# A four-layer graph network on eight cores: score-bank rotation, the opening of layer 1, row work in pairs, and two more mask steps on TensorE

**Trace summary.** The page is one execution under the profiler, slowest core; times in us unless marked ns, Lnnn a source line. Parts: engine busy times, 40 slices in busy tenths (PEclk is TensorE's granted clock), DMA queues, the critical chain, the costliest instruction groups (busy, mean ns, idle before and its releaser), DMA issues. The chain is left out here.

```text
span 217.0 us, 4945 instructions; the slowest of 8 cores (215.6 to 217.0 us)
## 1 busy us (share of the span) xinstructions
PE 186.9 (86%) x1709; PEld 126.2 (58%) x1731; DVE 172.2 (79%) x511; ACT 104.8 (48%) x161; POOL 127.2 (59%) x119
## 2 busy tenths in 40 slices
PE   6768889989999989888989989799998879787693
PEld 6435557658543436444546666556587766576683
DVE  2769994486699679778887887898998988999842
ACT  2175557433326544544555757221365734555461
POOL 3443465270643977878786599045488962038690
PEclk9999999999999999999999999999999999999999
DMA  4999200000111122100000000000000000000001
GB/s 120 250 328 309 40 0 3 3 2 0 33 44 42 44 52 53 37 0 3 3 2 3 0 3 3 0 0 3 2 0 0 3 0 0 6 0 0 24 27 48
DMA packets 8632, 8.08 MB, mean 37 GB/s; under 512 B 2208, under 2 KB 7584, under 8 KB 8608
## 3 DMA queue, kind: packets, MB, share of 16 engines
q1 hardware_dynamic: 8608, 7.76, 12.8%
HBM read 5.65 MB, written 0.52 MB: 28 GB/s over the span
## 5 line engine op out<-in xcount | busy, mean ns | idle before, releaser
L1431 POOL TENSOR_TENSOR p_lo<-p 128x1024 f16<-128x1024 f32 (+1 forms) x36 | 59.6, 1664 | 30.3 <-ACT p L938 30.1
L938 ACT ACTIVATE p<-bank 128x1024 f32<-128x1024 f32 (+1 forms) x48 | 42.2, 882 | 35.1 <-PE bank L663 22.4
L1469 POOL TENSOR_TENSOR p<-p,mask_t 128x512 f32<-128x512 f32 x28 | 32.3, 1180 | 15.7 <-DVE p L1310 15.3
L816 PE MATMUL bank<-v,adj_sb 128*128 128x129 f32 x256 | 35.5, 285 | 5.4 <-ACT adj_sb L968 4.7
L816 PEld LDWEIGHTS bank<-v,adj_sb 128*128 128x128 f32 x256 | 30.9, 191 | 9.8 <-issue 5.5
L1191 DVE CUSTOM_DVE_ANT_0 junk<-bank,mask_a 128x512 bf16<-128x512 f32 x40 | 26.4, 688 | 9.5 <-PE bank L619 8.8
L968 ACT ACTIVATE adj_sb<-p,s_col 128x512 f32<-128x512 f32 x32 | 23.1, 721 | 21.3 <-POOL p L1469 16.3
L1191 DVE CUSTOM_DVE_ANT_0 junk<-bank,mask_a,mx_half 128x512 bf16<-128x512 f32 x40 | 28.6, 748 | 3.4 <-PE bank L619 2.0
L1310 DVE SCALAR_TENSOR_TENSOR p<-adj_sb,s_fall,bank 128x512 f32<-128x512 f32 x28 | 19.8, 742 | 1.1 <-PE bank L799 1.1
L708 PEld LDWEIGHTS bank<-v,p 128*128 128x128 bf16 x256 | 16.4, 97 | 7.1 <-issue 4.8
L708 PE MATMUL bank<-v,p 128*128 128x66 f16 x256 | 18.4, 191 | 2.3 <-DVE p_lo L1197 0.7
(11 more groups left out here) (156 smaller groups left out, 366.7 us busy)
## 6 DMA issues: line engine op xcount, KB each, us to landing
adj_sb<-in_adj SPq DMA_DIRECT2D x8, 512.0 KB, 10.9
x_sb<-in_x SPq DMA_DIRECT2D x2, 256.0 KB, 4.0
st_k<-high SPq DMA_DIRECT2D x16, 32.0 KB, 1.8
st_q<-high SPq DMA_DIRECT2D x16, 32.0 KB, 1.9
out<-x_sb SPq DMA_DIRECT2D x4, 128.0 KB, 1.8
w_v<-in_v SPq DMA_DIRECT2D x4, 64.0 KB, 6.8
st_k<-low SPq DMA_DIRECT2D x8, 32.0 KB, 1.9
st_q<-low SPq DMA_DIRECT2D x8, 32.0 KB, 1.9
```

The lines of the kernel that those rows point to most:

```text
L816: last = pe.matmul(bank[:, bk, col:col + VW], p_gat[:, gat_step(layer, s) % P_PLACES, tile_cols(n)], values[:, kt], start=first, stop=(kt ...
L938: act.activation(p32[:, at, 0:width], flat, ACT.Exp, scale=scale).then_inc(exp_done, 1)
L1431: pool.tensor_tensor(p_lo[:, at, cols], p32[:, at, cols], p_hi[:, at, cols], ALU.subtract)\
L1469: pool.tensor_tensor(at, at, mask_t[:, kt, cols_of(hf)], ALU.add).then_inc(zm_pool, 1)
```

**Old kernel.**

- time, median of 3 runs: 220.06 us (219.21 to 220.63)
- the profiled execution's own time: 218.77 us
- its span, slowest of 8 cores: 217.0 us (cores 215.6 to 217.0)
- PE busy: 186.9 us (86%)
- PE weight loads busy: 126.2 us (58%)
- DVE busy: 172.2 us (79%)
- PE, value products of layers 2 and 3 (L816): 35.5 us in 32 steps, 1.11 us a step
- ACT busy: 104.8 us (48%)
- POOL busy: 127.2 us (59%)
- granted TensorE clock: 1.0 (0.998 to 1.0 by core)

**Computes.**

```python
def reference(x, adj, ...):                        # x (8, 1024, 128), adj (1024, 1024)
    h = relu(layernorm(x));  x = x + L0(h)
    h = relu(layernorm(x));  x = x + L1(h)
    h = relu(layernorm(x));  x = x + L2(h)
    h = relu(layernorm(x));  x = x + L3(h)
    return x

def L0(h, adj, Ws, Wt, Wc):                        # one head, scores of width 64
    e = (h @ Ws) @ (h @ Wt).T                      # 1024 x 1024
    return softmax(where(adj > 0, e, -9e15)) @ (h @ Wc)

def L1(h, adj, Wq, Wk, Wv, Wo, bo):                # 4 heads of width 32
    s = einsum('bhnd,bhmd->bhnm', Q, K) / sqrt(32)
    out = einsum('bhnm,bhmd->bhnd', softmax(where(adj != 0, s, -inf)), V)
    return merge_heads(out) @ Wo.T + bo

def L2(x, adj, W, a, node_weights, node_bias, gamma, beta):
    x = x * node_weights[:, None] + node_bias[:, None] + x
    h = layernorm(x @ W) * gamma + beta
    e = leaky_relu((h @ a1)[:, None] + (h @ a2)[None, :], 0.2)
    return elu(softmax(where(adj > 0, e, -9e15)) @ h + h)

def L3(h, adj, W, a):
    Wh = h @ W
    e = leaky_relu((Wh @ a1)[:, None] + (Wh @ a2)[None, :], 0.2)
    return softmax(where(adj > 0, e, -9e15)) @ Wh
```

**Change tried.** Layer 1: in its loop, a score item whose turn falls on the third rotating bank is no longer put into a step that opens a unit. In its opening, the first two score items come before the folding of the weights, and the low parts of queries and keys (QL) behind the normalised rows; the folding gets a bank of its own; the copies of high parts to the stacked operands no longer wait for the low parts. In layer 1's second half the rows are turned, rectified and projected to keys in two pairs of tiles; likewise in layers 2 and 3, where the statistics come in pairs too and the subtraction of the mean moves from VectorE to ScalarE. Layers 2 and 3: steps 8 and 9 get their mask from TensorE (FUSED); step 10's exponent goes ahead of the first division, and in layer 2 the exponent of step 15 ahead of the ELU; in layer 3 the spread of the second half's shifts comes one step later. The numbers of WARM products change, and layer 0's opening gets two more groups of them.

```diff
-ACT_ROWS = ((2, 0),)
+ACT_ROWS = ((2, 0), (2, 1), (3, 1))
+BY_PAIRS = ((1, 1), (2, 1), (3, 1))
+STATS_BY_PAIRS = ((2, 1), (3, 1))
 DVE_MASK = ()
 POOL_TILES = (2,)
-FUSED = (0, 1)
+FUSED = (0, 1, 8, 9)
...
-    put(*s1(0, 0, 1, 0), ("TURN", 1), ("MASK", 2), ("MASK", 3), *s1(0, 0, 3, 0), ("TURN", 3), ("SET1",))
-    put(*s1(0, 0, 0, 1), *s1(0, 0, 1, 1), *s1(0, 0, 2, 0), ("TURN", 2), *s1(0, 0, 3, 1), ("V", 0, 0), *s1(0, 0, 2, 1))
+    put(*s1(0, 0, 1, 0), ("TURN", 1), ("MASK", 2), ("MASK", 3), *s1(0, 0, 3, 0), ("WARM", 4, 7), ("TURN", 3), ("SET1",))
+    put(*s1(0, 0, 0, 1), *s1(0, 0, 1, 1), ("WARM", 2, 7), *s1(0, 0, 2, 0), ("TURN", 2), *s1(0, 0, 3, 1), ("V", 0, 0), *s1(0, 0, 2, 1))
...
-    put(("QK", 1, 1, 0), ("QK", 1, 0, 0), ("LN", 1, 1), ("QL", 1, 1, 0), ("QL", 1, 0, 0), ("V", 1, 0), ("FOLD",), ("WARM", 5, 4))
-    put(("NR", 1, 1), ("T", 1, 1), ("FOLD2",), ("BIAS", 0), *s1(1, 0, 0, 0), ("WARM", 2, 4), ("QK", 1, 1, 1), *s1(1, 0, 1, 0))
-    put(*s1(1, 0, 2, 0), *s1(1, 0, 3, 0), ("V", 1, 1), *s1(1, 0, 0, 1), *s1(1, 0, 1, 1), ("WARM", 3, 3), *s1(1, 0, 2, 1))
-    put(*s1(1, 0, 3, 1), ("WARM", 5, 3), ("M", 1, 0), ("QL", 1, 1, 1), ("VL", 1, 0), ("VL", 1, 1))
+    put(("QK", 1, 1, 0), ("QK", 1, 0, 0), ("LN", 1, 1), ("V", 1, 0), *s1(1, 0, 0, 0), *s1(1, 0, 1, 0), ("FOLD",), ("WARM", 5, 3), ("FOLD2",))
+    put(("NR", 1, 1), ("TP", 1, 1, 0), ("TP", 1, 1, 1), ("BIAS", 0), ("QL", 1, 1, 0), ("QL", 1, 0, 0))
+    put(("QK", 1, 1, 1), *s1(1, 0, 2, 0), *s1(1, 0, 3, 0), ("V", 1, 1), *s1(1, 0, 0, 1), *s1(1, 0, 1, 1), ("WARM", 3, 3), *s1(1, 0, 2, 1))
+    put(*s1(1, 0, 3, 1), ("WARM", 4, 3), ("M", 1, 0), ("QL", 1, 1, 1), ("VL", 1, 0), ("VL", 1, 1))
...
+            turn = sum(x[0] in ON_WORK_BANKS and x not in HELD_BANK for x in sched) % WK
+            if opens and s < steps - HT and waiting[0][0] == "S1" and turn == WK - 1:
+                break
...
-            put(("LN", 2, 1), ("WARM", 12), ("NR", 2, 1), ("T", 2, 1), ("WARM", 3), *g[0][0][2:], g[1][0][0], ("V", 2, 1))
+            put(("LN", 2, 1), ("WARM", 12), ("NR", 2, 1), ("TP", 2, 1, 0), ("TP", 2, 1, 1), ("WARM", 2), *g[0][0][2:], g[1][0][0],
+                ("VP", 1, 0), ("VP", 1, 1))
...
-            put(("T", 3, 1), ("SB", 3, 0), ("VC", 3, 0), *g[0][0][0:3], ("WARM", 2), ("SC", 3, 1), ("SV", 3, 1), ("WARM", 1))
-            put(("SB", 3, 1), ("SA", 3, 0), g[0][0][3], ("V", 3, 1), *g[0][1], ("WARM", 2), ("C", 3, 0), g[1][0][0])
+            put(("TP", 3, 1, 0), ("TP", 3, 1, 1), ("SB", 3, 0), ("VC", 3, 0), *g[0][0][0:3], ("WARM", 6), ("SC", 3, 1), ("SV", 3, 1), ("WARM", 2))
+            put(("SB", 3, 1), ("SA", 3, 0), g[0][0][3], ("V", 3, 1), *g[0][1], ("WARM", 5), ("C", 3, 0), g[1][0][0])
...
-        ahead[10] = [("DIV", layer, 0, 0), *exponent(10), ("DIV", layer, 0, 1), *exponent(11), *exponent(12)]
+        ahead[10] = [*exponent(10), ("DIV", layer, 0, 0), *exponent(11), ("DIV", layer, 0, 1), *exponent(12)]
         ahead[11] = [("POS", 0)] * (layer == 2) + exponent(13)
         ahead[12] = exponent(14)
-        ahead[13] = [("ELU", 0)] * (layer == 2) + exponent(15)
+        ahead[13] = exponent(15) + [("ELU", 0)] * (layer == 2)
...
-            if s == T:
-                put(("CB", layer, 1))
+            if s == (T if layer == 2 else T + 1):
+                put(("CM", layer, T), ("CB", layer, 1), ("CM", layer, T + 1))
...
+            stack_high(1, 0, 0)
+            stack_high(0, 0, 0)
+            stack_low(1, 0, 0)
+            stack_low(0, 0, 0)
+            stack_high(1, 1, 0)
+            stack(1, 0, 1)
+            stack_low(1, 1, 0)
+            stack(0, 0, 1)
+            stack(1, 1, 1)
...
+            def stack_high(i, hf, h):
+
+                sp.wait_ge(hi_ready, nth("QK", 1, i, hf))
+                rows, dst = slice(h * DH, (h + 1) * DH), (st_q, st_k)[i][h]
+                for n in (0, 1) if i == 0 else (0, 2):
+                    sp.dma_start(dst[n * DH:(n + 1) * DH, cols_of(hf)], high1[i][rows, cols_of(hf)])\
+                        .then_inc(st_in[i][h][hf], 16)
...
+            def transpose_pair(layer, hf, pair):
+                bk = take("TP", layer, hf, pair)
+                if (layer, pair) == (1, 1):
+                    pe.wait_ge(folded, 2)
+                for n in range(2):
+                    t = hf * HT + 2 * pair + n
+                    pe.wait_ge(ln_ready, HT * (nth("NR", layer, hf) - 1) + 2 * pair + n + 1)
+                    last = pe.transpose(bk[:, tile_cols(n)], hn[:, t], ident_f[:])
+                last.then_inc(wk_full, 1)
...
+            def project_pair(hf, pair):
+                bk = take("VP", hf, pair)
+                pe.wait_ge(h_ready, turned(2, hf, pair))
+                for n in range(2):
+                    last = pe.matmul(bk[:, tile_cols(n)], h_t[:, tile_cols(hf * HT + 2 * pair + n)], w_sb["v2"][:],
+                                     start=(n == 0), stop=(n == 1), skip_group_check=True)
+                last.then_inc(wk_full, 1)
...
+                if (i, hf) == (1, 1) and layer == 1:
+                    pe.wait_ge(qk_ready, nth("QL", 1, 1, 0))
+                    for pair in range(2):
+                        pe.wait_ge(h_ready, turned(1, 1, pair))
+                        at = slice(pair * 2 * P, (pair + 1) * 2 * P)
+                        last = pe.matmul(bk[:, at], weight[:], h_t[:, HALF + at.start:HALF + at.stop], start=(pair == 0),
+                                         stop=(pair == 1), skip_group_check=True)
+                    last.then_inc(wk_full, 1)
+                    return
...
-                act.wait_ge(var_ready, nth("LN", layer, hf))
                 for n in range(HT):
                     t = hf * HT + n
+                    if n % 2 == 0:
+                        act.wait_ge(var_ready, counted(layer, hf, n // 2 if (layer, hf) in STATS_BY_PAIRS else 1))
                     act.activation(hn[:, t], x_sb[:, t], ACT.Identity, bias=mean_var[:, hf, n, 0:1], scale=-1.0)\
                         .then_inc(ln_ready, 1)
...
+            def rectify_pair(layer, hf, pair):
+                bk = full("TP", layer, hf, pair)
+                at = hf * HALF + pair * 2 * P
+                act.activation(h_t[:, at:at + 2 * P], bk[:, 0:2 * P], ACT.Relu,
+                               scale=-1.0 if (layer, hf) in ACT_ROWS else 1.0).then_inc(h_ready, 1)
...
+                pairs = 2 if (layer, hf) in STATS_BY_PAIRS else 1
+                for pair in range(pairs):
+                    tiles = range(pair * 2, pair * 2 + 2) if pairs == 2 else range(HT)
+                    for n in tiles:
+                        last = dve.bn_stats(stats[:, hf, n], x_sb[:, hf * HT + n])
+                    last.then_inc(stat_s, 1)
+                    dve.wait_ge(stat_s, counted(layer, hf, pair if pairs == 2 else 1))
+                    for n in tiles:
+                        last = dve.bn_aggr(mean_var[:, hf, n], stats[:, hf, n])
+                    last.then_inc(var_ready, 1)
...
+            def gate_pair(hf, pair):
+
+                bk = full("VP", hf, pair)
+                dve.wait_ge(shift_ready, 1)
+                dve.wait_ge(folded, 1)
+                dve.wait_ge(gate_s, hf + 1)
+                for n in range(2):
+                    t = hf * HT + 2 * pair + n
```

More of the change, by code:

```diff
@@ L73 @@
              )
+ON_WORK_BANKS = ("FOLD", "T", "TP", "QK", "V", "VP", "TURN", "S1", "M", "OT", "WO", "SB", "SA", "SC", "FOLD2", "CM")
+HELD_BANK = {("FOLD",): 7, ("FOLD2",): 7, ("QK", 1, 1, 0): 4, ("QK", 0, 1, 0): 3, ("QK", 0, 1, 1): 4, ("T", 1, 0): 5, ("TP", 1, 1, 0): 3, ("TP", 1, 1, 1): 7, ("QK", 1, 1, 1): 4, ("V", 1, 0): 6,
+             ("V", 1, 1): 5, ("V", 0, 0): 5, ("QK", 0, 0, 1): 6,
+             ("SB", 2, 0): 4, ("SB", 2, 1): 7, ("SB", 3, 0): 4, ("SB", 3, 1): 7}
 def make_schedule():
@@ L217 @@
 SCHEDULE = make_schedule()
-ON_WORK_BANKS = ("FOLD", "T", "QK", "V", "TURN", "S1", "M", "OT", "WO", "SB", "SA", "SC", "FOLD2", "CM")
 WORK = [item for item in SCHEDULE if item[0] in ON_WORK_BANKS]
@@ L225, in nth, with turned, counted @@
     return [x for x in SCHEDULE if x[0] == item[0]].index(item) + 1
-HELD_BANK = {("QK", 0, 1, 0): 3, ("QK", 0, 1, 1): 4, ("T", 1, 0): 5, ("T", 1, 1): 3, ("QK", 1, 1, 1): 4, ("V", 1, 0): 6,
-             ("V", 1, 1): 5, ("V", 0, 0): 5, ("QK", 0, 0, 1): 6,
-             ("SB", 2, 0): 4, ("SB", 2, 1): 7, ("SB", 3, 0): 4, ("SB", 3, 1): 7}
+TURNED = [item for item in SCHEDULE if item[0] in ("T", "TP")]
+STATS = [item[1:] for item in SCHEDULE if item[0] == "LN"]
+def turned(layer, hf, pair=1):
+    return TURNED.index(("TP", layer, hf, pair) if (layer, hf) in BY_PAIRS else ("T", layer, hf)) + 1
+def counted(layer, hf, pair=1):
+    rows = STATS[:STATS.index((layer, hf)) + 1]
+    return sum(2 if x in STATS_BY_PAIRS else 1 for x in rows) - (1 - pair)
 ROTATED = [item for item in WORK if item not in HELD_BANK]
@@ L432, in wait_released @@
         def wait_released(eng, kind, *at):
-            if kind == "T":
-                eng.wait_ge(h_ready, nth(kind, *at))
```

(44 more changed lines are left out.)

**Effect.** The edit saved 0.74% of the run time.

The changed kernel takes 218.18 us, median of 20 executions (217.53 to 220.28), against 220.24 us for the kernel before in the same rounds (218.3 to 220.84). The ratio is 0.9926 with a 95% interval of 0.9906 to 0.9947: faster by 0.7%, about 1.6 us (1.2 to 2.1; the means differ by 1.66 us, the medians by 2.06 us). The forecast was 215.8 us. Executions in which the four cores of a die ran at a lower clock throughout are left out of every comparison; there are two, of 232 us, both of the kernel before with six unread products added.

The account below looks back on a forecast made before the run. No single engine was taken to bound the kernel, but chains between engines. Stage savings 1.0 + 0.5 + 1.2 + 1.5 + 0.9 = 5.1 us, cut to 4.3 us for new waits, gave 215.8 us, range 213.4 to 218.8.

Parts of the forecast that it names:

- new waits: Whole kernel: some of the 5.1 us sum is lost to waits appearing behind those removed, so 4.3 us is taken.
- The loop of layer 1: Layer 1's loop, neither TensorE nor VectorE full: passing the third bank by at a unit's opening saves 0.5 us in all.
- the way to the other side: Layer 1: passed-by score items pile up, maxima late, 9.7 us in 7 units, giving 225.2 us; slower by over 1%: 0.05.
- The opening of layer 2: Layer 2's start: subtraction leaves VectorE, values come in pairs, idle ahead of the gating shrinks; one chain, 1.2 us saved.
- The opening of layer 1: Layer 1's start: two scores in the root's wait and low parts behind the rows return 1.0 of 2.2 us VectorE idle.
- Late in layer 2: Layer 2's end: two fewer GpSimd masks and step 15 ahead let VectorE's ELU run nearly undisturbed, 1.5 us saved.
- Late in layer 3: Layer 3, GpSimd setting the pace: two masks fewer, 2.3 us, less step 10's late start and TensorE's pace, counted 0.9 us.
- The opening of layer 3: Layer 3's start: no gain, as turning the second half still stands ahead of the first spread.

**Why the forecast missed.**

The forecast was 4.3 us faster: a sum of 5.1 us of shorter stages, less something for new waits. Measured were 1.6 us. Shorter work is 0.5 us of it by the stages of the profiled executions (0.7 us by the median span of the cores that kept their clock, 216.2 against 215.5 us), and the rest was in no term. That the time of 218.18 us lies inside the forecast range of 213.4 to 218.8 us is luck: without the six unread products of layer 0's opening, to which the forecast gave no price, the changed kernel took 219.57 us, outside it.

**The main cause of the measured gain** is that TensorE keeps its full clock in layer 0's opening. In the kernel before, 25 of the 27 executions run beside the experiments had at least one core with a mean granted clock of 0.992 or less; those cores spanned 217.9 us against 216.2 us for the others (medians), and the time is that of the slowest of eight. In the changed kernel it is 5 of 20. The six unread products alone, added to the kernel before, brought 220.56 to 219.26 us, ratio 0.9947 (0.9928 to 0.9965). With them alone taken out of the changed kernel it took 219.57 instead of 218.18 us (1.4 us by these medians, 0.7 us by the ratios to the kernel before, 0.9958 and 0.9926, whose intervals overlap), and all 9 executions had such a core. In the trace of that kernel a core waits 1.97 us for a mask, and the clock then falls to half, 1.2 GHz, for the stretch from 18 to 20 us. The three slowed cores took 50.49 to 50.99 us for layer 0, the five others 48.92 to 49.50 us. The Trainium skill, TensorE: Matmul & The Clock Gate, section "What's actually happening", says that activity releases the throttle and idleness brings it back; the traces here agree, with the clock at 0.50 behind a stretch in which TensorE was busy for 0.44 of 2.00 us, and at 1.00 where it was busy for 1.89. They also show that idleness of this length does not always bring it: a core with a wait of 1.76 us kept its clock, and one with 1.70 us lost it, and why is open. The forecast had no term for it, because the profiled execution of the kernel before was one of the few without a slowed core: its clock row says 9 in all 40 slices and its cores say 0.998 to 1.0. The hint was in the times: that execution took 218.77 us, below all three timed ones (219.21 to 220.63).

**The loop of layer 1** was the step that failed most: forecast 0.5 us shorter, measured 1.55 us longer, a miss of 2.05 us. Two parts of the change did it, and neither is arithmetic.
- Holding back a score item at a unit's opening was taken for a saving. It moves the item behind the next step's products, and VectorE waits for it: with this rule alone taken out of the changed kernel the loop was 1.12 us shorter. The forecast did name this as the way to the other side, but at 9.7 us, nine times too large.
- The order of the copies was not in the forecast at all. SyncE issues one copy in 0.62 us, from 65 us on one behind the other, and the fourth unit waits for the last of its head's. The new order put one more copy behind the queue's wait, and the unit began 0.58 us later; with three copies moved ahead of the wait, and nothing else, the loop was 1.14 us shorter.

With that rule out and the copies moved, both together, the loop took 66.95 us and the kernel 216.49 us, ratio 0.9838 (0.98 to 0.9877).

**The opening of layer 2** was forecast at 1.2 us and gave 0.14 us. Turning the rows and making the values in pairs, and taking the subtraction from VectorE, did shorten the chain: the idle time ahead of the gating fell from 0.50 to 0.22 us. But they brought an addition of 8 columns on VectorE forward into a GpSimd operation of 1.26 us, and it took 0.90 instead of 0.17 us, ending with it. With GpSimd's operation moved away the stage gained a further 0.73 us. The Trainium skill, SBUF — State Buffer, section "SBUF: two separate sides", says that VectorE with two SBUF inputs and GpSimd hold a common port pair exclusively, the other blocking fully; 148.53 and 148.51 us, the ends of the two, agree with that. The remaining 0.3 us of the forecast was not traced further.

**The opening of layer 1** was forecast at 1.0 us and gave 0.46 us: right in kind, too large. Of VectorE's 2.23 us of idle time 0.5 us went away. The chain from the last normalised row to the first score on the new keys takes 2.15 us instead of 2.62 us, but the rows themselves begin 0.22 us later: the second of the two scores that were moved into the wait for GpSimd's root still occupies VectorE when the root is there, at 56.03 us, and the rows begin at 56.28 us. Behind that first score VectorE has one score fewer to read (0.61 us), but waits 0.31 us for the next. This is read from the traces of core 1.

**Late in layer 2** 1.5 us was forecast and 1.33 us came. The size was right, the mechanism only in part, and that is luck. The forecast had VectorE's ELU run nearly undisturbed, near 0.76 us; it took 1.82 us (2.47 us before), with GpSimd's masks beside it throughout. The stretch follows GpSimd's last mask, which ends 12.42 us after the spread of the second half's shifts in the kernel before and 11.10 us after it in the changed one (core 1). Two masks fewer took 2.1 us off. The exponent of step 15, now ahead of the ELU, took away a wait of 1.02 us, while other waits of GpSimd grew by 0.26 us. And the first mask starts 1.55 us later, behind the exponents of the two steps that need no mask. This is read from the traces; the two moves were not run one by one.

**Late in layer 3** 0.9 us was forecast and 0.44 us came. Two masks fewer took 2.2 us from GpSimd (2.3 us were forecast). Of that 1.4 us went because its first mask starts later, behind the exponents of the two steps that need none (203.42 against 201.76 us, of which 0.3 us is the stretch itself starting later), and 0.44 us because GpSimd waits 0.23 and 0.21 us for exponents that stand between VectorE's divisions. The forecast had named the late start and priced it, together with TensorE's pace, at 1.4 us; the two waits are what it lacked. This, too, is read from the traces.

**The opening of layer 3** was forecast at nothing and got 0.35 us longer. The first maxima follow the second half's division 0.24 us sooner, but TensorE now has six unread products (1.46 us from 182.96 us) instead of two ahead of the second half's score columns, and VectorE waits 0.52 us for these where it had not waited. The timeline of the changed kernel, core 1, TensorE and VectorE:

```profile
182.96 1.46 PE L897 MATMUL bank<-mask_a,ident_b 128*128 128x512 bf16 x6
...
184.51 1.05 PE L822 MATMUL bank<-w_s,h_t 128*128 128x2 f32 x8
...
185.60 0.17 DVE L1183 TENSOR_TENSOR s_col<-bank,rstd 128x8 f32<-128x8 f32 x1 [0.52 <-PE bank L822]
```

This is read from the traces; it was not run alone.

**What to carry to other kernels.**

- Look at the times of all executions and at the clock of every core before reasoning from one trace. A trace that is faster than the median may be one in which the thing that costs the time did not happen, and a kernel timed by its slowest core pays whenever one of eight has it.
- Reordering one engine's work also reorders the queues that wait for it. Count what stands behind each wait of the queue, copies included, before and after; where the queue is full, each item more is its full length late.
- Holding work back to save one engine a wait can leave another with nothing to do: here it cost 1.12 us in a loop in which neither of the two was full. And a shorter chain moves operations in time: ask what they will now run beside.
- A term that comes out at the right size may have come out for another reason. Look in the trace at the operation that was meant to get shorter, and at what really ended the stage.

**What the runs showed of the hardware.**

- The granted clock fell to half behind a wait of TensorE of 1.97, 1.97 and 1.70 us on three cores of one execution, with shorter waits behind it, and stayed full behind waits of 1.76, 1.26 and 0.83 us on the five others. The three spanned 217.5 to 217.7 us, the five 215.2 to 216.2 us.
- An addition of 8 columns on VectorE, 0.17 us with that operation moved away, lasted 0.90 us beside an elementwise operation of GpSimd and ended with it.
- Copies from SBUF to SBUF of 32 KB were issued by SyncE every 0.62 us (one in each trace took 1.8 us), and the products that waited for them began 2.0 us after the last issue, in the kernel before and in the changed one.
